# One softmax by class in the last feed forward, turned values in two small attentions, and one meeting of the engines between stages

### Which function is being tuned?

```python
def L2_attn(x):                       # 16 heads of 16
    q, k, v = split(x @ W_qkv)
    k = (k - mean(k)) / sqrt(var(k) + 1e-5)          # per head
    return (causal(q @ k.T) @ v) @ W_o               # no softmax

def L3_ffn(x):                        # 16 heads of 16, the first REG = 5 tokens are registers
    q, k, v = split(x @ W_qkv)
    sim = mean over heads of cosine(q[REG:], guide)
    sim = (sim - sim.min()) / (sim.max() - sim.min())
    pos = sim > 0.9                                  # class of each token
    logits = (q * 0.25) @ k.T
    def masked_attn(tok):                            # keys: registers and tok
        return softmax(where(registers | tok, logits, -inf)) @ v
    x_pos, x_neg = masked_attn(pos), masked_attn(~pos)
    registers' rows: (x_pos + x_neg) * 0.5
    other rows:      x_pos where pos, else x_neg
    return out @ W_proj + b_proj
```

### What was edited?

The second meeting of the engines after a stage goes away: the semaphores of a stage are cleared by GpSimd, and their numbers rest for one stage before they are used again; one meeting is left after the last stage. Both small stages lay v out in pairs of heads, zero elsewhere, so that the value product gives the turned result (features on the partitions, 32 columns of the array per product), and the transposition of y goes away. In both, ScalarE makes the masked queries. In the last feed forward each token's keys are masked by its own class, so one softmax serves all ordinary rows; the five register rows get a second, small one (80 rows: 16 heads by 5), and the shares of 0.5 are applied when the rows are normalised. Each head's maximum, mask and sum are single instructions with an accumulating output. The similarity is worked out while ScalarE makes the masked queries. In the diff below, the lines that the last feed forward loses are left out; they stand in the kernel above.

```diff
@@ -38,6 +38,9 @@
+    resting = []
     def __init__(self, nc, name, fast=0, held=0):
         self.fast, self.arena_size = fast, ARENA - fast - held
         self.nc, self.name, self.ctx, self.sems = nc, name, ExitStack(), {}
@@ -54,8 +57,12 @@
...
+        for sem in Stage.resting:
+            self.nc.release_semaphore(sem)
+        numbers = sorted(sem.num for sem in self.sems.values())
...
-        self.nc.all_engine_barrier()
+        Stage.resting = [self.nc.alloc_semaphore(f"{self.name}_rests_{n}", num=n) for n in numbers]
...
@@ -1864,8 +1871,63 @@
...
+    def act_heads(self, act, gain):
+        s = self.s
+        act.wait_ge(s.sem("qkT_ps"), 1)
+        act.activation(self.qkT[:, :, :], cols(self.ps_a, 4), ACT.Copy).then_inc(s.sem("qkT"), 1)
+        act.wait_ge(s.sem("gain"), 1)
+        act.wait_ge(s.sem("qkT"), 1)
+        for h in range(self.H):
+            act.activation(self.qd[:, h, :], self.qkT[:, h // 8, :], ACT.Copy, scale=gain[:, h % 8:h % 8 + 1]).then_inc(s.sem("qd"), 1)
...
+class PairedValues:
+    def __init__(self, s, ps_y):
+        self.s, self.ps_y = s, ps_y
+        self.v, self.yT = s.sb("v_pairs", [128, 16, 32]), s.sb("yT", [128, DC, T])
+    def slot(self, w):
+        return self.v[:, :, :].rearrange("p (i w) e -> p i w e", w=2)[:, :, w, 16 * w:16 * w + 16]
+    def dve_clear(self, dve):
+        dve.memset(self.v[:, :, :], 0.0).then_inc(self.s.sem("v_clear"), 1)
+    def act(self, act, v):
+        s = self.s
+        act.wait_ge(s.sem("v_clear"), 1)
+        for w in range(2):
+            act.activation(self.slot(w), v.rearrange("p (i w e) -> p i w e", w=2, e=16)[:, :, w, :], ACT.Copy).then_inc(s.sem("v_pairs"), 1)
+    def pe(self, pe, c, probs, more=None):
+        s = self.s
+        pe.wait_ge(s.sem("v_pairs"), 2)
+        for w in range(2):
+            for i in range(4):
+                h = 8 * c + 2 * i + w
+                mm = pe.matmul(self.ps_y[32 * i:32 * i + 32, c * T:(c + 1) * T], self.v[:, h, :], probs(h),
+                               start=(w == 0), stop=(w == 1), skip_group_check=True)
+        if more is not None:
+            for w in range(2):
+                for i in range(4):
+                    h = 8 * c + 2 * i + w
+                    mm = pe.matmul(self.ps_y[32 * i:32 * i + 32, c * T:c * T + more[1]], self.v[:, h, :], more[0](h),
+                                   start=False, stop=(w == 1), skip_group_check=True)
+        mm.then_inc(s.sem("y_ps"), 1)
+    def dve(self, dve):
+        s = self.s
+        for c in range(DC):
+            dve.wait_ge(s.sem("y_ps"), c + 1)
+        dve.tensor_copy(self.yT[:, :, :], cols(self.ps_y)).then_inc(s.sem("yT"), 1)
...
@@ -1882,6 +1944,17 @@
         sp.dma_start(self.w[:, :, :], self.A[self.w_dram]).then_inc(self.s.sem("w_out_in"), 16)
         if self.bias:
             sp.dma_start(self.bias[:, :], self.A[self.bias_dram].partition_broadcast(128)).then_inc(self.s.sem("b_out_in"), 16)
+    def pe_turned(self, pe, yT):
+        s = self.s
+        pe.wait_ge(s.sem("w_out_in"), 16)
+        pe.wait_ge(s.sem("yT"), 1)
+        pe_dense(pe, self.ps_o[:, 0:D], lambda c: yT[:, c, :], lambda c: self.w[:, c, :]).then_inc(s.sem("out_ps"), 1)
+    def dve_turned(self, dve, link):
+        s, x = self.s, self.x
+        dve.wait_ge(s.sem("out_ps"), 1)
+        link(dve.tensor_tensor(x[:, :], x[:, :], self.ps_o[:, 0:D], ALU.add))
     def pe(self, pe):
         s = self.s
@@ -1918,6 +1991,7 @@
...
+        pv = PairedValues(s, ps_y)
...
@@ -1929,23 +2003,26 @@
         def _(pe):
             hd.pe_project(pe)
             hd.pe_scores(pe)
-            for h in range(16):
-                pe.wait_ge(s.sem("st"), h // 4 + 1)
-                mm = pe.matmul(ps_y[:, 16 * h:16 * h + 16], st[:, h // 4, h % 4, :], hd.v(h), start=True, stop=True)
-            mm.then_inc(s.sem("y_ps"), 1)
-            op.pe(pe)
+            for c in range(DC):
+                pe.wait_ge(s.sem("st"), 2 * c + 2)
+                pv.pe(pe, c, lambda h: st[:, h // 4, h % 4, :])
+            op.pe_turned(pe, pv.yT)
         @block.scalar
         def _(act):
             hd.nx.act(act)
             act.wait_ge(s.sem("k_var"), 1)
             act.activation(std[:, :], var[:, :], ACT.Sqrt).then_inc(s.sem("k_std"), 1)
+            pv.act(act, hd.qkv[:, 512:768])
+            hd.act_heads(act, A["head_mask"])
             keys.act_mask(act, raw, keys.late)
         @block.vector
         def _(dve):
             link = linker(dve, s.sem("dve_steps"))
             hd.dve_project(dve, link)
+            pv.dve_clear(dve)
+            dve.sem_inc(s.sem("gain"), 1)
             k = hd.qkv[:, 256:512].rearrange("p (h e) -> p h e", h=16)
             sq3 = sq[:, :].rearrange("p (h e) -> p h e", h=16)
             link(dve.tensor_reduce(mu[:, :], k, AX.X, ALU.add))
@@ -1957,14 +2034,12 @@
             dve.wait_ge(s.sem("k_std"), 1)
             dve_rsqrt(dve, link, mu[:, :], std[:, :], var[:, :])
             dve.tensor_tensor(k, k, add_cols(mu[:, :], 16), ALU.mult).then_inc(s.sem("qkv_ready"), 1)
-            hd.dve_heads(dve)
             for g in range(4):
                 dve.wait_ge(s.sem("scores"), g + 1)
                 dve.tensor_tensor(st[:, g, :, :], cols(hd.ps_h[g], 4),
                                   A["causal"][:, :].unsqueeze(1).to_broadcast([128, 4, T]), ALU.mult).then_inc(s.sem("st"), 1)
-            dve.wait_ge(s.sem("y_ps"), 1)
-            dve.tensor_copy(op.y[:, :], ps_y[:, 0:D]).then_inc(s.sem("y_ready"), 1)
-            op.dve(dve, link)
+            pv.dve(dve)
+            op.dve_turned(dve, link)
 class SmallSoftmax:
@@ -2078,80 +2153,161 @@
     REG = 5
+    R = 16 * REG
     with Stage(nc, "l3f") as s:
...
+        hd = SmallHeads(s, A, x, ident, "L3_ffn_W_kqv")
...
+        ps_2 = hd.ps_b[0:R, 256:256 + T]
+        pv = PairedValues(s, ps_y)
...
         @block.tensor
         def _(pe):
+            def scores(g):
+                pe.wait_ge(s.sem("qd"), 4 * g + 4)
+                pe.matmul(hd.ps_h[g][:, :], hd.qkT[:, 2 + g // 2, :], hd.qd[:, 4 * g:4 * g + 4, :],
+                          start=True, stop=True).then_inc(s.sem("scores"), 1)
             hd.pe_project(pe)
...
+            pe.wait_ge(s.sem("qk"), 1)
+            pe_transposes(pe, hd.ps_a, hd.qkv, ident, 4).then_inc(s.sem("qkT_ps"), 1)
+            scores(0)
             pe.wait_ge(s.sem("sim"), 1)
             pe.matmul(ps_m[0:1, 0:T], sim[:, 0:1], ident[:, :], start=True, stop=True).then_inc(s.sem("srow_ps"), 1)
+            scores(1)
             pe.wait_ge(s.sem("pos"), 1)
             pe.matmul(ps_m[:, 128:256], A["ones"][0:1, :], pos[:, :], start=True, stop=True)
             pe.matmul(ps_m[:, 256:257], pos[:, :], A["ones"][0:1, 0:1], start=True, stop=True).then_inc(s.sem("pos_ps"), 1)
...
+            pe.wait_ge(s.sem("qr"), 2)
+            pe.wait_ge(s.sem("v_pairs"), 2)
+            for c in range(DC):
+                mm = pe.matmul(ps_2, qr[:, c, :, :].rearrange("p h r -> p (h r)"), hd.qkT[:, c, :], start=(c == 0), stop=(c == DC - 1))
+            mm.then_inc(s.sem("scores2"), 1)
+            scores(2)
+            scores(3)
+            def turned(g):
+                pe.wait_ge(s.sem("p"), g + 1)
+                for h in range(4 * g, 4 * g + 4):
+                    mm = pe.transpose(hd.ps_h[g][:, (h % 4) * T:(h % 4 + 1) * T], p[:, h, :], ident[:, :])
+                mm.then_inc(s.sem("pT_ps"), 1)
+            def values(c):
+                pe.wait_ge(s.sem("pT"), 2 * c + 2)
+                pv.pe(pe, c, lambda h: pT[:, h, :], (lambda h: p2T[:, REG * h:REG * h + REG], REG))
+            turned(0)
+            pe.wait_ge(s.sem("p2"), 1)
+            pe.transpose(hd.ps_a[:, 0:R], p2[:, :], ident[0:R, 0:R]).then_inc(s.sem("p2T_ps"), 1)
+            turned(1)
+            pe.wait_ge(s.sem("p2T"), 1)
+            turned(2)
+            values(0)
+            turned(3)
+            values(1)
+            pe.wait_ge(s.sem("wo_in"), 16)
+            pe.wait_ge(s.sem("yT"), 1)
+            pe_dense(pe, hd.ps_b[:, 0:D], lambda c: pv.yT[:, c, :], lambda c: wo[:, c, :]).then_inc(s.sem("out_ps"), 1)
         @block.scalar
         def _(act):
             hd.nx.act(act)
             act.wait_ge(s.sem("n2"), 1)
...
+            act.activation(nrm[:, 1, :], n2[:, 1, :], ACT.Sqrt).then_inc(s.sem("nrm"), 1)
+            act.wait_ge(s.sem("qkv_ps"), 1)
+            pv.act(act, hd.ps_b[:, 0:D])
+            act.wait_ge(s.sem("n2"), 2)
+            act.activation(nrm[:, 0, :], n2[:, 0, :], ACT.Sqrt).then_inc(s.sem("nrm"), 1)
+            act.wait_ge(s.sem("qkT_ps"), 1)
+            act.activation(hd.qkT[:, :, :], cols(hd.ps_a, 4), ACT.Copy).then_inc(s.sem("qkT"), 1)
+            act.wait_ge(s.sem("hm4"), 1)
+            act.wait_ge(s.sem("qkT"), 1)
+            for h in range(16):
+                act.activation(hd.qd[:, h, :], hd.qkT[:, h // 8, :], ACT.Copy, scale=hm4[:, h % 8:h % 8 + 1]).then_inc(s.sem("qd"), 1)
+            def exp(g):
```

(131 more changed lines are left out.)

### What did one profiled run look like?

The page is one execution under the profiler, slowest core; times in us unless marked ns, Lnnn a source line. Parts: engine busy times, 40 slices in busy tenths (PEclk is TensorE's granted clock), DMA queues, the critical chain, the costliest instruction groups (busy, mean ns, idle before and its releaser), DMA issues. The chain is left out here.

```text
span 2895.9 us, 68705 instructions
## 1 busy us (share of the span) xinstructions
PE 2611.0 (90%) x25956; PEld 2216.5 (77%) x25956; DVE 1712.4 (59%) x4344; ACT 1378.4 (48%) x2583; POOL 676.6 (23%) x894
## 2 busy tenths in 40 slices
PE   7999999999999999996869999999665779999973
PEld 6888888888888888875758888888454567888852
DVE  4566565665656655665855655555553457666526
ACT  4555555555555555543635655555200114555531
POOL 1323123230232302220134455542010110010100
PEclk9999999999999999997989999999877789999985
DMA  4011110111101111004620111110426543444210
GB/s 159 14 53 40 52 52 14 52 40 52 52 14 52 40 53 40 14 23 183 216 81 34 65 65 65 65 69 2 184 81 237 206 159 101 131 129 129 65 34 19
DMA packets 65112, 227.22 MB, mean 78 GB/s; under 512 B 12300, under 2 KB 22240, under 8 KB 59328
## 3 DMA queue, kind: packets, MB, share of 16 engines
q1 hardware_dynamic: 62128, 209.63, 21.2%
q0 software_dynamic: 2304, 8.39, 0.8%
q10 hardware_dynamic: 368, 4.92, 0.4%
HBM read 196.85 MB, written 26.05 MB: 77 GB/s over the span
## 5 line engine op out<-in xcount | busy, mean ns | idle before, releaser
L458 PE MATMUL l0x_psum<-l0x_fast 128*128 128x512 f32 x1764 | 433.4, 398 | 3.5 <-DVE l0x_fast L671 2.3
L458 PEld LDWEIGHTS l0x_psum<-l0x_fast 128*128 128x128 f32 x1764 | 324.0, 189 | 69.7 <-DVE l0x_fast L671 2.6
L593 ACT ACTIVATE l0x_sbuf<-l0x_sbuf 128x896 f32<-128x896 f32 x224 | 233.4, 1042 | 231.4 <-DVE l0x_sbuf L691 231.4
L1592 ACT ACTIVATE ahead<-l3x_psum 128x512 f32<-128x512 f32 x392 | 221.0, 597 | 200.3 <-PE l3x_psum L1533 193.6
L1660 DVE CUSTOM_DVE_ANT_0 l3x_sbuf<-l3x_psum,key_bias,l3x_sbuf 128x896 f32<-128x896 f32 x224 | 249.5, 1150 | 94.0 <-PE l3x_psum L1515 78.2
L438 PE MATMUL l0x_psum<-l0x_fast 128*128 128x448 f32 x1344 | 293.4, 368 | 4.9 <-POOL l0x_fast L790 4.8
L438 PEld LDWEIGHTS l0x_psum<-l0x_fast 128*128 128x128 f32 x1344 | 252.6, 189 | 29.8 <-issue 5.0
L691 DVE CUSTOM_DVE_ANT_0 l0x_sbuf<-l0x_psum,l0x_sbuf 128x896 f32<-128x896 f32 x224 | 249.0, 1149 | 21.6 <-PE l0x_psum L473 21.6
L823 POOL TENSOR_TENSOR l0x_sbuf<-l0x_sbuf 128x2 f32<-128x2 f32 x112 | 32.3, 289 | 897.0 <-ACT l0x_sbuf L610 897.0
L677 DVE TENSOR_TENSOR l0x_fast<-l0x_psum,l0x_fast 128x448 fp32r<-128x448 f32 x224 | 136.8, 616 | 138.5 <-ACT l0x_fast L568 138.5
L1531 PE MATMUL l3x_psum<-l3x_fast,key_bias 128*128 128x256 f32 x784 | 208.9, 296 | 0.7 <-DVE l3x_fast L1670 0.7
(11 more groups left out here) (703 smaller groups left out, 5314.9 us busy)
## 6 DMA issues: line engine op xcount, KB each, us to landing
ahead<-in_L_ffn_W SPq DMA_DIRECT2D x32, 1024.0 KB, 4.8
last_keys<-ctx_high SPq DMA_DIRECT2D x98, 224.0 KB, 3.3
l0x_sbuf<-in_ctxT SPq DMA_DIRECT2D x14, 896.0 KB, 6.2
l0x_sbuf<-in_ctx_rows SPq DMA_DIRECT2D x14, 896.0 KB, 4.5
ctx_high<-l0x_fast SPq DMA_DIRECT2D x14, 896.0 KB, 7.8
ctx_low<-l0x_fast SPq DMA_DIRECT2D x14, 896.0 KB, 10.3
soon<-in_ctxT SPq DMA_DIRECT2D x14, 896.0 KB, 5.0
ahead<-in_ctx_pairs SPq DMA_DIRECT2D x56, 224.0 KB, 3.6
```

What stands on the lines that cost most here:

```text
L458: mm = pe.matmul(ps[:, :], x[:, c, t * T:(t + 1) * T], weights[w][:, c, :], start=(j == 0), stop=(j == len(products) - 1))
L593: act.activation(self.p[:, (2 * m + a) % 4, 0:width], self.sm[:, a, 0:width], ACT.Exp, scale=-1.0, bias=self.negm[:, n % 2, 2 * pr + a:2 * ...
L1592: act.activation(p[:, u % R, :, :, :].rearrange("p h a t -> p (h a t)"), ps_t[slot["tiles", u]][:, :], ACT.Exp).then_inc(s.sem("p"), 1)
```

### What were the times without the change?

| what | value |
|---|---|
| time before, median of 3 runs | 2902.53 us (2902.0 to 2906.33) |
| the profiled execution's own time | 2897.6 us |
| its span | 2895.9 us |
| PE busy | 2611.0 us (90% of the span) |
| DVE busy | 1712.4 us (59%) |
| ACT busy | 1378.4 us (48%) |
| POOL busy | 676.6 us (23%) |

### What was expected?

The prediction took VectorE's serial chain in the last feed forward as the main bound. From 2902.5 us it subtracted 30.5 there and 6 for the stage gaps, 36.5 in all, giving 2866 us, range 2859 to 2874.

### What happened to the run time?

Faster: a run takes 1.6% less time than it did.

The changed kernel takes 2855.19 us (2853.9 to 2858.04) against 2902.27 us before (2900.97 to 2906.33). The ratio is 0.9837, with a 95% interval from 0.9820 to 0.9854: 47.1 us less, or 42 to 52. The two profiled executions differ by 42.5 us (2897.6 to 2855.07; spans 2895.9 and 2853.3).

What follows compares the result with a forecast made beforehand.

Steps and rivals of the forecast that it cites:

- The main cause: Last feed forward, a serial chain: 28 us in place of 60 from projection copy to last addition, booked at -30.5 us.
- 8.4 us from the copy of the projection to the mask: Last feed forward: 8.4 us to the finished mask instead of 16.5, the similarity no longer waiting behind masked queries and scores.
- The forecast's 11 us of VectorE for the softmax: Last feed forward: 16 masked maxima, four normalisations of 1.1, the register rows and the copies need 11 us of VectorE.
- the 8.5 us for what follows: Last feed forward, after the softmax: transposes, values, projection and addition add 8.5 us.
- The 0.3 us per masked maximum: Last feed forward: 0.17 us per head from a 128x512 pass of 0.70, plus a fixed part, estimated at 0.3 each.
- the 1.5 us kept for handshakes: Last feed forward: 1.5 us allowed for handshakes on top of the 28 us chain.
- The 32.8 us that the forecast gave the two softmaxes and their mixing: Last feed forward before the change: two softmaxes and their mixing take 32.8 us, from 2848.48 to 2881.24.
- Its way to end slower: Last feed forward: 16 maxima and 16 exponentials over 1 us each, unoverlapped, 32 us; later key masks 6 more; about 2909 us, slower 0.02.
- The step that failed: Between stages: 0.45 us of a 1.25 us gap estimated for the second meeting; 13 boundaries give -6 us.
- The masked small attention: VectorE's chain shrinks about 3 us, but ScalarE's key-mask passes, pushed back 6 us, would end near 2272; nothing booked.
- The products in column tiles: Column-tiled value products run four at a time, judged from 6272 records in 195.7 us in the first stage.

### Why the forecast had the cause right and the size too small

**The main cause** is the last feed forward, as forecast: with the new version of that stage alone the kernel took 2870.06 us against 2901.98, 31.9 us less (ratio 0.9892, 0.9876 to 0.9907). The forecast booked 30.5 here. Within the stage, the stretch from the finished class mask to the normalisation that the chain runs through fell from 31.65 to 8.94 us; VectorE is busy in nearly all of it in both kernels. With one softmax kept but done in the old separate passes it took 14.97. So, of these 22.7 us, 6.0 went with the fused instructions, and the other 16.7 with the second softmax, the mixing of the two, and the fourth group, which the chain no longer waits for on VectorE; these three were not run apart. In the trace before, the second softmax takes 11.5 us of VectorE (8.1 for its passes over the scores and 3.4 for its sums), and the two passes per group that the mixing adds to a plain normalisation take 5.6. That is an estimate of 17.1 us for these two together, about the whole 16.7. The mask comes 6.9 us earlier, since VectorE works on the similarity while ScalarE makes the masked queries. The forecast had 8.1: it counted 8.4 us from the copy of the projection to the mask, and 9.5 were measured. There the similarity, ready at 2826.86, waits 2 us on PE behind the scores of the first four heads, which take 1.92 us. The values, without 16-column products and without the second transposition, save 3.5 us more.

**The terms inside it.** The forecast's 11 us of VectorE for the softmax were right: the fourth normalisation ends at 2843.92, 11.2 us after the first maximum starts. But the 8.5 us for what follows (transposes, values, projection, addition) were 6.4, because PE already multiplies the first half of the heads while the fourth group is normalised. The 0.3 us per masked maximum was 0.27 (1.08 us for four, accumulator reads included), and the 1.5 us kept for handshakes were not used: 27.1 us in all from the copy to the end of the last addition, where 28 and 1.5 were forecast. The 32.8 us that the forecast gave the two softmaxes and their mixing held 1.1 us of PE's transposes; its sum does not use that figure. Its way to end slower, 16 maxima and 16 exponentials of over 1 us each in turn, did not come: they start every 0.27 and 0.39 us and run side by side. That case was also added up too high: 32 us and 6 us on top of the forecast's 2866 make 2904, not 2909.

**The step that failed** is the price of the second meeting of the engines after each stage: the forecast put it at 0.45 us for each of 13 gaps, 6 us in all. With only that meeting removed from the kernel before, it took 2891.53 us against 2901.98, 10.4 less (ratio 0.9965, 0.9951 to 0.9978), and the traces of the kernels before and after show 9.7 us over the 13 gaps, 0.75 each: a gap between two blocks went from between 1.05 and 1.82 us to between 0.52 and 0.60. The mechanism was right and this size was wrong: the forecast split one gap of 1.25 us by guess and gave the meeting the smaller part. The gap that is left contains the one remaining meeting, so the wait for the clearing and the second meeting were the larger part; the two were not run apart. This step explains 4.4 us of a miss of 10.6; the rest is told below, with the sum.

**The masked small attention** was booked at nothing, and that held, for the reason given: with its new version alone the kernel took 2902.17 us against 2901.76 (ratio 1.0001, 0.9992 to 1.0010). VectorE's chain became 2.8 us shorter (about 3 forecast), but ScalarE spends 4.78 us on sixteen masked queries before its ten key-mask passes. Counted from the stage's first statistics, the last of them now ends 6.2 us later (6 forecast), 3.1 us after the last addition, and so ends the stage. With the masked queries on VectorE again in the changed kernel, the stage fell from 33.2 to 29.5 us. The Trainium skill (VectorE: DVE Perf Modes, section "The TRN2 errata — SBUF-src ops pay a fixed extra latency per instruction") says that operations of VectorE and ScalarE that read from on-chip memory (SBUF) pay a fixed extra latency each, and gives 350 cycles for a ScalarE copy of 128 elements, an estimate of 0.29 us at its 1.2 GHz; the trace agrees with that figure, 4.78 / 16 = 0.30 us, and VectorE did the same work at 0.20 (3.22 / 16). That the extra latency is fixed, no run here shows.

**The products in column tiles** went as forecast, four at a time. In the masked small attention sixteen records 32 columns wide take 0.65 us, twice over, where 32 records 16 columns wide took 3.64 us before, at a granted clock of 1.00 of full speed both times. Not all of that is the tiling: the weights loaded for each record also shrank, from 128x128 to 128x32. The Trainium skill (TensorE: Matmul & The Clock Gate, section "Why this matters for your kernels") says that products whose outputs lie on different groups of 32 partitions run concurrently; the trace agrees: in the last feed forward fifteen of these records take 1.00 us, 0.07 each, and four untiled records as long as they (transposes of 128x128, right before them, at the same granted clock of 0.50) take 1.08, 0.27 each.

**The sum and the range.** The forecast booked 36.5 us and the kernel lost 47.1, so 10.6 are missing. The meeting accounts for 4.4 of them (10.4 against 6) and the last feed forward for 1.4 (31.9 against 30.5); the masked small attention takes 0.4 back. The other 5 us lie beyond the single parts, which give 31.9 + 10.4 - 0.4 = 41.9 us together, and their cause stays open. The traces do not show them: the spans of the profiled executions differ by 42.6 us, as the changed stages and gaps do, and the ten stages that the change does not touch, each from its first statistics to its last addition, take 2770.1 us together before and 2770.5 after. But the profiled execution of the kernel before, 2897.6 us, is at the fast end of its own, while that of the changed kernel is at its median. Executions of one and the same kernel lie up to 6.6 us apart with slightly different granted clocks: eleven of the kernel with only the new masked small attention took from 2896.9 us, at a mean granted clock of 0.941 of full speed, to 2903.5, at 0.937. Over the traces of all seven kernels (before, after, and the five that change or undo one part) the ten untouched stages vary from 2770.1 to 2776.5 us. Whether the 5 us are more than this scatter was not shown. With the meeting at its measured price the forecast would have been 2861.6, and with all three parts as measured 2860.6, both inside its range; only with the open 5 us does the time fall below it.

### What carries over to other kernels?

In a serial stage at the end of a program, count the passes of the engine that is busy throughout: here dropping a whole softmax with its mixing went with most of 16.7 us, and fusing the masking, the maximum and the sum of exponentials saved 6.0 more. Price a meeting of the engines from the idle time ahead of each stage, over all boundaries, not from one gap: here leaving out the second meeting, and with it the wait for the clearing, saved 0.75 us, 13 times. Before moving work to an engine that looks free, look at what it does next: sixteen small operations ahead of ten passes over loaded masks made ScalarE the one that ends the stage.

### What did the runs show of the hardware that was not expected?

An accumulating instruction shows as two records in the trace: a 128x128 masked maximum on VectorE is followed by an accumulator read of 0.08 us, and an exponential on ScalarE by one of 0.19 us. From the timeline of the kernel after:

```profile
2833.05 0.35 DVE L2330 CUSTOM_DVE_ANT_0 l3f_sbuf<-l3f_psum,l3f_sbuf 128x128 f32<-128x128 f32 x1
...
2833.32 0.08 DVE L2330 DVE_READ_ACCUMULATOR2_ANT l3f_sbuf<- 128x1 f32 x1
2833.32 0.35 DVE L2330 CUSTOM_DVE_ANT_0 l3f_sbuf<-l3f_psum,l3f_sbuf 128x128 f32<-128x128 f32 x1
...
2833.56 0.39 ACT L2261 ACTIVATE l3f_sbuf<-l3f_sbuf 128x128 f32<-128x128 f32 x1
...
2833.85 0.19 ACT L2261 ACTIVATION_READ_ACCUMULATOR l3f_sbuf<-l3f_sbuf 128x1 f32 x1
...
2833.95 0.39 ACT L2261 ACTIVATE l3f_sbuf<-l3f_sbuf 128x128 f32<-128x128 f32 x1
```

The exponentials still start every 0.39 us and the maxima every 0.27 us, against 0.70 us for one plain 128x512 pass over four heads. So one fused instruction per head (1.08 us for four) beats the three separate passes of four heads each (2.04 us), although each is small.
